# Adding the rows of experts 56 to 59 in single transfers at the end of a 64-expert layer

**Profiler page.** One profiled execution on the slowest core, in us unless ns is written; L12 is line 12 of the kernel. 1 busy time (PEld: TensorE's weight loads), 2 busy tenths in 40 slices (PEclk: granted clock), 3 DMA queues, 4 the chain that ended last, 5 costly groups with the idle time before them and its releaser, 6 DMA issues. The chain is left out here.

```text
span 1311.3 us, 27715 instructions
## 1 busy us (share of the span) xinstructions
PE 1187.1 (91%) x9550; PEld 1033.2 (79%) x9550; DVE 761.0 (58%) x1759; ACT 543.3 (41%) x930; POOL 552.2 (42%) x714
## 2 busy tenths in 40 slices
PE   1898969998899986999789999999999999999993
PEld 0455537776687845999679999999999999999992
DVE  4677747785577667898534454544545445445441
ACT  1566741111343433777334444343444433434330
POOL 4344112221242444333221655554555556455644
PEclk9999979999999987999889999999999999999997
DMA  7422110004666516111077988888888888898822
GB/s 197 139 45 44 23 41 1 0 0 94 166 162 166 142 41 238 38 37 36 26 268 250 308 274 290 278 271 289 276 298 281 272 291 272 274 305 276 290 41 26
DMA packets 92932, 221.74 MB, mean 169 GB/s; under 512 B 15297, under 2 KB 64441, under 8 KB 92474
## 3 DMA queue, kind: packets, MB, share of 16 engines
q1 hardware_dynamic: 68986, 192.01, 43.3%
q0 software_dynamic: 19712, 24.79, 9.3%
q10 hardware_dynamic: 4160, 4.00, 1.1%
HBM read 197.75 MB, written 24.12 MB: 169 GB/s over the span
## 5 line engine op out<-in xcount | busy, mean ns | idle before, releaser
L2310 PE MATMUL ps<-xt,wring 128*128 128x160 f32 x3072 | 442.0, 301 | 0.7 <-ACT xt L2243 0.7
L2310 PEld LDWEIGHTS ps<-xt,wring 128*128 128x128 f32 x3072 | 423.5, 191 | 7.7 <-issue 6.6
L2177 DVE TENSOR_TENSOR gt<-ps,sil 128x384 f32<-128x384 f32 x128 | 71.0, 555 | 324.5 <-ACT sil L2250 324.5
L2127 POOL DMA_INDIRECT out<-za,to_a x64 | 102.2, 1596 | 202.7 <-DVE zq L2208 93.1
L2250 ACT ACTIVATE sil<-ps 128x480 f32<-128x480 f32 x128 | 73.1, 571 | 260.4 <-PE ps L2310 260.4
L121 PE MATMUL ps<-w_hi,gt_hi 128*128 128x256 f32 x384 | 115.3, 300 | 0.0
L121 PE MATMUL ps<-w_lo,gt_hi 128*128 128x256 f32 x384 | 108.4, 282 | 0.0
L121 PE MATMUL ps<-w_hi,gt_lo 128*128 128x256 f32 x384 | 108.4, 282 | 0.0
L2265 ACT ACTIVATE gt_hi<-gt 128x384 fp32r<-128x384 f32 x128 | 67.0, 524 | 95.8 <-DVE gr L2178 95.8
L415 DVE TENSOR_REDUCE qpad<-ps 128x2 f32<-128x512 f32 x128 | 83.7, 688 | 32.8 <-PE ps L594 32.2
L2130 POOL DMA_INDIRECT out<-zq,to_b x64 | 85.7, 1340 | 19.5 <-issue 19.5
(11 more groups left out here) (265 smaller groups left out, 2520.0 us busy)
## 6 DMA issues: line engine op xcount, KB each, us to landing
wring<-in_experts SPq DMA_DIRECT2D x148, 768.0 KB, 5.7
w2x<-in_experts SPq DMA_DIRECT2D x32, 768.0 KB, 7.6
wring<-in_experts SPq DMA_DIRECT2D x16, 576.0 KB, 6.8
ks<-k_dram SPq DMA_DIRECT2D x24, 256.0 KB
qs<-q_dram SPq DMA_DIRECT2D x24, 256.0 KB
k_dram<-kparts SPq DMA_DIRECT2D x8, 512.0 KB, 2.9
q_dram<-qparts SPq DMA_DIRECT2D x8, 512.0 KB, 4.0
ctx_t<-in_ctx_t ACTq DMA_DIRECT2D x6, 512.0 KB, 5.4
```

The source lines that it names most:

```text
L2127: pool.indirect_dma_start(a["out"], bass.IndirectOffsetOnAxis(ap=to_a[:, s % 2:s % 2 + 1], axis=0), za[:, s, :], None, compute_op=ALU.add) ...
L2177: dve.tensor_tensor(gt[:, s % 2, f, :], up[:, :, 0:P], sil[:, h, :, 0:P], ALU.mult)
L2310: ins = pe.matmul(ps[:, UP + 2 * h + n, f * CAP:(f + 1) * CAP], w1[s % RING][:, d, c:c + P], xt[:, s, d, :], start=(d == 0), stop=(d == 1))
```

**Starting point.**

- Time, median of 3: 1313.31 us (1310.46 to 1313.98)
- Profiled execution, its span: 1311.3 us
- PE busy: 1187.1 us, 91%
- DVE busy: 761.0 us, 58%
- ACT busy: 543.3 us, 41%
- POOL (GpSimd) busy: 552.2 us, 42%
- share of the chain that ended last: PE: 45%
- share of the chain: DMA out<-zq,to_b: 2%

**Task.**

```python
buf = jnp.zeros((NUM_EXPERTS, CAPACITY, H), x.dtype).at[se, rank].set(x[st], mode='drop')
h = jnp.einsum('ech,efh->ecf', buf, expert_w1)          # 64 x 160 x 1536
x1, x2 = jnp.split(h, 2, axis=-1)
out = jnp.einsum('ecf,ehf->ech', x1 * jax.nn.silu(x2), expert_w2)   # 64 x 160 x 256
y = out[se, jnp.clip(rank, 0, CAPACITY - 1)]
y = jnp.where(valid[:, None], y * sw[:, None].astype(y.dtype), 0.0)
combined = jnp.zeros((T, H), x.dtype).at[st].add(y)     # two experts may add to the same token
return (shared_out + combined).reshape(B, S, H)
```

**Change tried.** The additions of experts 56 to 59 leave the pairs: first the 128 rows of 56, 57, 58 and 59, each as a transfer of its own that waits for its own scaled rows and for the landing of everything before it, then the 32 rows of 56, 57, 58 and 59 in the same manner. They come after the loop, with experts 60 to 63 behind them in pairs as before. In DVE's last step the scaling of expert 61 and of the rests of experts 60 and 61 moves ahead of the wait for expert 63's activation.

```diff
-                if known(e, RING + 1):
+                if known(e, RING + 1) or (isinstance(e, int) and e > LAST):
                     return
-                if isinstance(e, int) and e > LAST:
-                    late = e - LAST - 1
-                    for n in (LAST - RING + 2 * late, LAST - RING + 2 * late + 1):
-                        add(n, n // TURNS, n % TURNS, None if n < LAST else E1 // RING)
-                else:
-                    add(e - RING - 1, i - (s < RING + 1), (s - RING - 1) % TURNS)
+                add(e - RING - 1, i - (s < RING + 1), (s - RING - 1) % TURNS)
+
+            def add_first_rows(e, issued):
+
+                slot = issued % 2
+                nc.gpsimd.tensor_copy(to_a[:, slot:slot + 1], g.list_a[:, e:e + 1]).then_inc(to_ready, 1)
+                pool.wait_ge(to_ready, issued + 1)
+                pool.wait_ge(z_ready, e + 1)
+                apart(pool)
+                pool.wait_ge(added, 16 * issued)
+                apart(pool)
+                pool.indirect_dma_start(a["out"], bass.IndirectOffsetOnAxis(ap=to_a[:, slot:slot + 1], axis=0),
+                                        za[:, e % TURNS, :], None, compute_op=ALU.add).then_inc(added, 16)
+
+            def add_last_rows(e, issued, groups):
+
+                slot, r, p = issued % 2, e % RING, e // RING % 2
+                nc.gpsimd.tensor_copy(to_b[:, slot:slot + 1], g.list_b[:, e:e + 1]).then_inc(to_ready, 1)
+                pool.wait_ge(to_ready, issued + 1)
+                pool.wait_ge(zq_ready, groups)
+                apart(pool)
+                pool.wait_ge(added, 16 * issued)
+                apart(pool)
+                n = slice(CAPX * r, CAPX * r + CAPX)
+                pool.indirect_dma_start(a["out"], bass.IndirectOffsetOnAxis(ap=to_b[:, slot:slot + 1], axis=0),
+                                        zq[n, p, :], None, compute_op=ALU.add).then_inc(added, 16)
 
             steps(pool, E1, body, TURNS)
-            add(E1 - 2, E1 // TURNS - 1, TURNS - 2, E1 // RING + 1)
-            add(E1 - 1, E1 // TURNS - 1, TURNS - 1, E1 // RING + 2)
+            before = 2 * (LAST - RING)
+            for n in range(RING):
+                add_first_rows(LAST - RING + n, before + n)
+            for n in range(RING):
+                add_last_rows(LAST - RING + n, before + RING + n, E1 // RING - 1)
+            for n, groups in ((0, E1 // RING), (1, E1 // RING), (2, E1 // RING + 1), (3, E1 // RING + 2)):
+                e = LAST + n
+                add(e, E1 // TURNS - 1, e % TURNS, groups)
             pool.wait_ge(added, 32 * E1)
...
             def body(e, i, s):
+                last = isinstance(e, int) and e == E1 - 1
                 keep_weights(e, i, s)
+                if last:
+                    scale(e - 2, (s - 2) % TURNS)
+                    scale_rests(E1 // RING - 1, 1, E1 // RING - 1, 0, 2)
                 hidden(e, i, s, 0)
                 if not known(e, 1):
                     rest_of_hidden(e - 1, (s - 1) % TURNS, 1)
-                if not known(e, 2):
+                if not known(e, 2) and not last:
                     scale(e - 2, (s - 2) % TURNS)
                 rest_of_weights(e, s)
                 rest_of_hidden(e, s, 0)
                 if s % RING == 1 and not known(e, RING):
                     q = 2 * i + s // RING - 1
                     scale_rests(q, (s // RING - 1) % 2, q)
-                if isinstance(e, int) and e == E1 - 1:
-                    scale_rests(E1 // RING - 1, 1, E1 // RING - 1, 0, 2)
                 hidden(e, i, s, 1)
```

**After the run.** About level: a run takes 0.32% more time than it did.

The kernel after takes 1318.16 us in the median of 20 runs (1314.83 to 1322.52), the kernel before 1313.74 us in 20 runs beside it. The ratio is 1.0032, 95% interval 1.0021 to 1.0043, which is 4.2 us slower (2.8 to 5.6). The profiled execution has a span of 1315.6 us against 1311.3 us, 4.3 us more. The experiments further down were taken beside 31 other runs of the kernel before, with a median of 1315.59 us, and their ratios are to these; the two medians of the same kernel, 1313.74 and 1315.59 us, lie 1.9 us apart.

The account below looks back on a forecast made before the run. The chain of additions to the output was taken to bound the end. Start at 1254.7 plus 32.4 us of single transfers puts expert 60 2.8 us later; discounted to +2 us, this gave 1315.3 us, range 1312.0 to 1318.0.

Parts of the forecast that it names:

- What bounds the end: At the kernel's end, the chain of additions to the output sets the time; neither PE nor DVE is on this stretch.
- What the early start gives: Expert 56 no longer waits for zq: its first rows leave at about 1254.7 us, 7.1 us sooner than before.
- What the splits cost: Experts 56 to 59 as eight single transfers, 4.5 us and 3.6 us each: 32.4 us in place of 22.5 us.
- a discount for transfers that travel alone: 32 rows with no 128 rows ahead may land sooner than 2.9 us; at 0.3 us each, 1.6 us remain; +2 us taken.
- its own sum of 2.8 us: Expert 60's start: 1254.7 + 32.4 = 1287.1 us against 1284.30, so 2.8 us later, and all behind it shifts.
- The strongest case that the forecast made for a faster kernel: Transfers alone land in 3.3 and 2.3 us, eight take 28.2 us, expert 60 starts at 1282.9; kernel 1311.9 us; no chance given.
- The earlier scaling: Scaling expert 61 and the rests of 60 and 61 earlier gives nothing: ready before the chain gets to expert 60.
- the slower side: Whole kernel slower by over 0.3%: chance 0.14, beside 0.82 for within 0.3% and 0.04 for faster by over 0.3%.

**Why the forecast was right in direction, and which of its sizes were short.**

**The main cause.** Taking the pairs of experts 56 to 59 apart costs 10.3 us: eight single transfers take 32.8 us where four pairs took 22.5 us, because the 32 rows used to leave 1.88 us behind the 128 rows of their expert and now wait until these have landed, 3.8 us after their issue, and 0.72 us more until they can start. That is 2.6 us for each of the four. Leaving expert 56's wait for the rests gives back about 6 us: its first rows start 1255.75 us into the span in place of 1261.79. The rest, 4.2 us, is the measured loss (ratio 1.0032, 1.0021 to 1.0043). The kernel before with nothing but a wait between the two transfers of those pairs was 12.2 us slower (8.4 to 16.2), without an early start, a new order or other code behind the loop; the 10.3 us lie in this interval. With one expert split, the same early start gave a ratio of 0.9984 (0.9965 to 1.0002), and the scaling moved ahead by itself 0.9994 (0.9973 to 1.0015).

**What bounds the end: right.** The forecast said that the chain of additions sets the end, and that neither PE nor DVE is on it. Expert 60 starts 4.2 us later and the span is 4.3 us longer, with the busy time of DVE the same to 0.1 us and PE's last product 0.13 us later (its last matmuls start at 1287.41 us, 1287.28 before).

**What the early start gives: right in kind, 1.0 us too much.** The forecast had the first rows of expert 56 leave at 1254.7 us, from a landing of 2.9 us for expert 55's 32 rows. That was the median of nine such transfers; this one took 3.5 us in the kernel before and takes 3.6 us in the kernel after (landing times between 1249 and 1262 us, before and after):

```profile
out<-zq,to_b POOLq DMA_INDIRECT x1, 3.5
...
out<-zq,to_b POOLq DMA_INDIRECT x1, 3.6
```

So 0.6 us of this was to be read in the trace of the kernel before. The transfer was issued 0.3 us later besides, so that the start came at 1255.75.

**What the splits cost: right, 0.4 us too little.** Forecast 32.4 us, measured 32.8 us: 4.52 to 4.66 us for each transfer of 128 rows, 3.53 to 3.71 us for each of 32 rows.

**The step that failed: a discount for transfers that travel alone.** The forecast took 0.8 us off its own sum of 2.8 us, since 32 rows with nothing ahead of them might land sooner. They don't: in the kernel after they landed 2.8 us after their issue, alone and in pairs (2.9 us in the pairs of the kernel before), and in the kernel with two experts split the two alone took 3.3 us. The strongest case that the forecast made for a faster kernel rested on the same thought, 3.3 us for 128 rows and 2.3 us for 32 rows alone, and measured were 3.8 and 2.8 us. The four misses add up: 2.0 forecast + 0.8 discount + 0.7 landing of expert 55 + 0.3 its later issue + 0.4 singles = 4.2 us.

The Trainium skill, DMA: Bandwidth & Descriptors, in the section on the anatomy of one DMA on the GpSimd path, says that a transfer costs about 2.0 us whatever its size, most of it the confirmation that the last byte has been written, and that the bytes come on top at 436 GB/s. In kind the trace agrees: 32 rows, a quarter of the bytes, take 2.8 us to land and 128 rows 3.8 us. In size it doesn't: by the page's formula 128 and 32 rows (131 and 33 KB) would differ by 0.2 us, an estimate from that page, and they differ by 1.0 us here, each counted from the start of its issue. That the confirmation is most of it, no run here shows.

**The earlier scaling: right.** The forecast was that it gives nothing. The rests of experts 60 and 61 are scaled from 1273.62 us in place of 1281.17, and expert 60 is added from 1288.53 (1284.30 before), so they were not waited for in either kernel. With this part alone the ratio was 0.9994 (0.9973 to 1.0015), which shows no effect, but could not show one of under 2.0 us.

**The numbers.** Forecast were 1315.3 us, 1312.0 to 1318.0, and 0.82 for a change within 0.3%. The median of 20 runs, 1318.16 us, is 0.2 us above the range. The forecast started from a median of three runs, 1313.31 us; from there the ratio of 1.0032 gives 1317.5 us, inside it. That ratio lies on the bound of 0.3%, a little on the slower side, which had 0.14, and its interval (1.0021 to 1.0043) reaches to both sides. Without the discount the sum would have given 1316.1 us, and 0.82 would have been too much for a change within 0.3%.

**What to carry to other kernels.**

In a chain of transfers that must land one after the other, the number of landings in a row counts for more than the bytes: two independent transfers under one wait cost 5.6 us, the same two under a wait each 8.2 us, while a quarter of the rows makes one transfer only 1.0 us shorter. Taking a pair apart to start its first half early can pay only for as many pairs as the idle time ahead covers: 6 us of earlier start against 2.6 us for each pair split is room for two, not four. With one pair split the second half still has to wait for its own data, and the gain in the trace was 1.8 us; with two split it was none in the trace. Neither was clearly faster than the kernel before (ratios 0.9984, 0.9965 to 1.0002, and 0.9981, 0.9962 to 1.0000). When one particular wait opens the new schedule, read the landing of that transfer, not the median of its kind.

**What the runs showed that had not been expected.**

In the kernel after, a transfer of 32 rows lands 2.8 us after its issue whether it travels alone or 1.88 us behind 128 rows, so the transfer ahead of it costs it nothing that can be seen there. Single ones were slower, with and without a transfer ahead: 3.6 us behind expert 55's 128 rows, 3.3 us for the two alone in the kernel with two experts split.

In the traces of five of the six kernels single instructions of GpSimd at the end take 0.4 to 1.5 us longer: a copy of one column 1.97 us in place of 0.66 (kernel after, where it cost the chain only some 0.1 us), issues 3.06 and 1.99 us in place of 1.57 (only the scaling moved), 2.85 and 2.09 us in place of 1.34 (one expert split), 2.47 us in place of 1.57 and copies of 1.82 and 2.16 us in place of 0.66 (overlap taken away), and a copy of 1.08 us (two experts split). In the one profiled execution of the kernel before there is none as long in the last eight pairs. What causes them stays open; a span of one trace is therefore not good to 2 us in this stretch.
